# Local-attention stack: softmax probabilities scaled before their transposes, and z computed in transposed form

**Profile.** One profiled execution on the slowest core, in us unless ns is written; L12 is line 12 of the kernel. 1 busy time (PEld: TensorE's weight loads), 2 busy tenths in 40 slices (PEclk: granted clock), 3 DMA queues, 4 the chain that ended last, 5 costly groups with the idle time before them and its releaser, 6 DMA issues.

```text
span 2750.5 us, 70345 instructions
## 1 busy us (share of the span) xinstructions
PE 2518.7 (92%) x27016; PEld 2016.2 (73%) x27016; DVE 1975.0 (72%) x3380; ACT 1715.8 (62%) x4821; POOL 1177.3 (43%) x732
## 2 busy tenths in 40 slices
PE   6899999999699997999989998999968999999997
PEld 5677877777577776777767776777757778778775
DVE  7788878888466665666656665666668888788884
ACT  4677778777555554555545554555536777877875
POOL 7888777888400001000010000000049888778882
PEclk8999999999999999999999999999979999999999
DMA  5111111111100000000000000000001111111111
GB/s 132 31 30 36 29 35 32 32 32 35 46 9 8 8 1 14 9 4 8 1 14 9 8 4 10 9 8 8 1 7 32 32 32 33 34 31 40 40 40 26
DMA packets 82205, 65.29 MB, mean 24 GB/s; under 512 B 39389, under 2 KB 64777, under 8 KB 81929
## 3 DMA queue, kind: packets, MB, share of 16 engines
q1 hardware_dynamic: 81929, 61.57, 9.3%
HBM read 10.17 MB, written 2.10 MB: 4 GB/s over the span
## 4 chain that ended last, share of the span: by engine, by line
PE 67%; DVE 11%; issue 8%; ACT 8%; DMA 3%; POOL 2%; SPq 1%; DVEq 0%; POOLq 0%; ACTq 0%
PE ps_z L995 8%; PE ps_qk L962 7%; PE ps_v L981 5%; PE ps_z L344 4%; PE ps_qk L249 3%; PE ps_s L321 3%; PE ps_z L295 3%; PE ps_w L1020 3%; PE ps_t L361 3%; DMA h<-y 3%; PE ps_w L1011 3%; PE ps_v L249 3%; DVE ca_nmax L1278 2%; PE ps_w L1025 2%; PE ps_t L331 2%
## 5 line engine op out<-in xcount | busy, mean ns | idle before, releaser
L855 POOL TENSOR_TENSOR rn<-ss,minus_half 128x16 f32<-128x16 f32 x128 | 377.9, 2952 | 88.5 <-DVE ss L704 80.4
L505 ACT ACTIVATE probs<-ps_s,nmax 128x128 f32<-128x128 f32 x1024 | 364.1, 381 | 41.4 <-DVE nmax L715 40.7
L1147 ACT COPY ca_pt<-ps_t 128x128 f32<-128x128 f32 (+3 forms) x384 | 163.8, 427 | 330.6 <-PE ps_t L981 330.2
L849 POOL TENSOR_TENSOR t<-t 128x1024 f32<-128x1024 f32 x128 | 303.9, 2374 | 75.6 <-DVE t L692 73.2
L995 PE MATMUL ps_z<-ca_pt,va 128*64 128x128 f32 x4608 | 307.2, 278 | 0.0
L1361 POOL TENSOR_SCALAR xn<-x,ca_mv,ca_rstd 128x128 f32<-128x128 f32 x24 | 18.7, 788 | 621.2 <-PE ps_qk L1036 621.2
L962 PE MATMUL ps_qk<-qm 64*128 64x512 f32 (+2 forms) x1152 | 278.0, 367 | 5.8 <-ACT ca_p L1171 5.8
L962 PE MATMUL ps_s<-qm 64*128 64x512 f32 (+2 forms) x1152 | 277.9, 366 | 0.0
L995 PEld LDWEIGHTS ps_z<-ca_pt,va 128*64 128x64 f32 x4608 | 246.3, 136 | 42.2 <-issue 37.5
L644 POOL TENSOR_TENSOR ln_ve<-ln_mv,eps_t 128x4 f32<-128x4 f32 x16 | 3.3, 204 | 629.4 <-DVE ln_mv L628 629.4
L1171 ACT ACTIVATE ca_p<-ps_qk,ca_nmax 128x128 f32<-128x128 f32 (+7 forms) x256 | 190.5, 744 | 114.9 <-DVE ca_nmax L1278 111.8
(11 more groups left out here) (196 smaller groups left out, 6803.3 us busy)
## 6 DMA issues: line engine op xcount, KB each, us to landing
v_mix<-v_cur SPq DMA_DIRECT2D x248, 128.0 KB, 2.4
m_cur<-m_sb SPq DMA_DIRECT2D x32, 256.0 KB, 2.5
h<-y SPq DMA_DIRECT2D x30, 128.0 KB
h<-y SPq DMA_DIRECT2D x30, 127.0 KB
result<-x SPq DMA_DIRECT2D x8, 256.0 KB, 2.6
x<-in_x_in SPq DMA_DIRECT2D x4, 448.0 KB, 7.6
cos_t<-in_rot_cos SPq DMA_DIRECT2D x2, 512.0 KB, 6.4
sin_t<-in_rot_sin SPq DMA_DIRECT2D x2, 512.0 KB, 7.8
```

The source lines that it names most:

```text
L505: e = sc.activation(probs[:, h, :], ps_s[:, P * h:P * h + P], ACT.Exp, bias=nmax[:, v % 2, h:h + 1], accum_out=rsum[:, v % 2, h:h + 1])
L849: g.tensor_tensor(t1[:, s % 2, :, :, :], t1[:, s % 2, :, :, :], t2[:, :, :, :], ALU.add)\
L855: g.tensor_tensor(rn[:, :], ss[:, :], minus_half[:, :], ALU.pow).then_inc(S["powered"], 1)
L1147: sc.copy(ca_pt[:, i % 2, h, GROUP * g:k1, :], ps_t[:, 0:P * (k1 - GROUP * g)])\
```

**Starting point.**

| | before |
|---|---|
| time, median of 3 runs | 2759.46 us (2758.84 to 2761.29) |
| profiled execution: its own time / its span | 2753.93 us / 2750.5 us |
| PE busy | 2518.7 us (92% of the span), 27016 instructions |
| DVE busy | 1975.0 us (72%), 3380 instructions |
| ACT busy | 1715.8 us (62%), 4821 instructions |
| POOL busy | 1177.3 us (43%), 732 instructions |
| 200 to 280 us (stack, pass 0): PE, DVE, ACT, POOL busy | 74.37, 67.08, 60.63, 70.41 of 80 us |
| 640 to 2000 us (mostly the causal attention) | PE 1266.92 of 1360 us, DVE 883.68, POOL 88.35 |
| the costliest group of POOL, L855, power of 128x16 | 128 times, mean 2952 ns |
| chain of waits that ended last, by engine | PE 67%, DVE 11%, issue 8%, ACT 8% |

**Reference program.**

```python
x = x + 0.5 * _L0_ffn_ref(_layernorm(x), ...)    # stack, pass 0
x = x + _L0_attn_ref(_layernorm(x), ...)         # causal attention
x = x + 0.5 * _L0_ffn_ref(_layernorm(x), ...)    # stack, pass 1

def _layer(x, wqkv, qs, ksc, wo, lg, lb, w1, b1, w2, b2):      # DEPTH = 2 of these
    h = shift_token(x)
    q, k, v = split(h @ wqkv)                  # 8 heads of 64
    q, k = rotary_xpos(l2norm(q) * qs, l2norm(k) * ksc)
    attn = softmax(where(mask, -max, q @ k.T)) # 64 queries against 128 keys
    x = x + (attn @ v) @ wo
    h = layernorm(shift_token(x)) * lg + lb
    a, g = split(h @ w1 + b1)
    return x + (a * gelu(g)) @ w2 + b2
```

**Modification.**

- `norm_z` is gone. Instead `norm_probs` multiplies the unit's whole probability tile (128x1024, f32, in SBUF) by the reciprocal row sums, in place, before PE transposes it. It stands ahead of `q_out` in slots with k = 1 and behind it in the others.
- `values` swaps the roles of its operands, so that z comes out transposed; `turn_z` is gone and `z_out` copies directly. It waits for the two halves of the transposed probabilities separately. In slots with k = 2 `z_out` stands ahead of the second four exponentials.
- The clamp of the sums of squares becomes a `tensor_tensor` with a constant tile, and comes behind `add_ffn`.
- `place_tile` makes its small column copies ahead of its wait.
- The statistics of entering tiles, the finishing of leaving tiles and their store move from k = 1 (the store from k = 2) to k = 3.

```diff
         half_ident = sb("half_ident", [P, 2, P], BF16)
         minus_half = sb("minus_half", [P, 2 * HEADS])
         eps_t = sb("eps_t", [P, T])
+        norm_floor = sb("norm_floor", [P, 2 * HEADS])
         spare = sb("spare", [P, 1])
         warm = sb("warm", [P, 2])
...
                     mm.then_inc(S["s_made"], 1)
 
                 def turn_probs(v):
-                    pe.wait_ge(S["exp_done"], U + v + 1)
+                    pe.wait_ge(S["p_normed"], U + v + 1)
                     for g, dst, done in ((0, ps_t, "p_lo_turned"), (1, ps_w, "p_hi_turned")):
                         for j in range(GROUP):
-                            mm = pe.transpose(dst[:, P * j:P * j + P], probs[:, GROUP * g + j, :], ident[:])
+                            mm = pe.transpose(dst[:, P * j:P * j + P], probs[:, slot(GROUP * g + j), :], ident[:])
                         mm.then_inc(S[done], 1)
 
                 def values(v):
                     pe.wait_ge(S["v_ready"], U + v + 1)
                     pe.wait_ge(v_own[b], 16 * (N + m + 1))
                     wait(pe, v_prev[b], 16 * ((NT - 1) * p + m))
-                    pe.wait_ge(S["pt_lo"], U + v + 1)
-                    pe.wait_ge(S["pt_hi"], U + v + 1)
-                    for h in range(HEADS):
+                    for j in range(PAIRS):
+                        if j in (0, PAIRS // 2):
+                            pe.wait_ge(S[("pt_lo", "pt_hi")[2 * j // PAIRS]], U + v + 1)
                         for w in range(2):
-                            mm = pe.matmul(ps_z[W * w:W * w + W, DH * h:DH * h + DH],
-                                           probs_t[:, slot(h), W * w:W * w + W],
-                                           (v_mix, v_cur)[w][:, b, DH * h:DH * h + DH],
-                                           start=True, stop=True, skip_group_check=True)
+                            for r in range(2):
+                                h = 2 * j + r
+                                mm = pe.matmul(ps_z[W * r:W * r + W, P * j + W * w:P * j + W * w + W],
+                                               (v_mix, v_cur)[w][:, b, DH * h:DH * h + DH],
+                                               probs_t[:, h, W * w:W * w + W],
+                                               start=True, stop=True, skip_group_check=True)
                     mm.then_inc(S["z_made"], 1)
-
-                def turn_z(v):
-                    pe.wait_ge(S["z_normed"], U + v + 1)
-                    for j in range(PAIRS):
-                        mm = pe.transpose(ps_z[:, P * j:P * j + P], z_n[:, 2 * j:2 * j + 2, :], ident[:])
-                    mm.then_inc(S["z_turned"], 1)
...
                 if k == 3 and tile(i - 2):
                     widen(i - 2, 0)
                     widen(i - 2, 1)
-                if unit(s - 3):
-                    turn_z(s - 3)
                 if k == 3 and tile(i - 2):
                     widen(i - 2, 2)
...
 
             def place_tile(i):
 
-                act.wait_ge(S["turned_in"], N + i + 1)
                 wait(act, S["h_ready"], N + i)
                 par, src = i % 2, ps_w[:, :].rearrange("p (b t) -> p b t", b=B)
+                if i % T:
+                    for part in (h_lo, h_hi):
+                        sc.copy(part[W:P, par, :, 0], part[W:P, 1 - par, :, P])
+                act.wait_ge(S["turned_in"], N + i + 1)
+                if i % T == 0:
+                    for part in (h_lo, h_hi):
+                        sc.activation(part[W:P, par, :, 0], src[W:P, :, 0], ACT.Copy, scale=0.0)
                 sc.copy(h_hi[0:W, par, :, 0:P], src[0:W]).then_inc(S["h_hi"], 1)
-                sc.copy(h_hi[W:P, par, :, 1:P + 1], src[W:P])
-                for part in (h_lo, h_hi):
-                    if i % T:
-                        e = sc.copy(part[W:P, par, :, 0], part[W:P, 1 - par, :, P])
-                    else:
-                        e = sc.activation(part[W:P, par, :, 0], src[W:P, :, 0], ACT.Copy, scale=0.0)
-                e.then_inc(S["h_hi"], 1)
+                sc.copy(h_hi[W:P, par, :, 1:P + 1], src[W:P]).then_inc(S["h_hi"], 1)
 
             def split_rest():
...
                 def exponentials(v, half):
                     if half == 0:
                         act.wait_ge(S["max_ready"], U + v + 1)
+                        wait(act, S["p_hi_turned"], U + v)
                         wait(act, S["inverted"], U + v - 1)
                     for h in range(GROUP * half, GROUP * half + GROUP):
...
                                   bias=b1_col[0:HROWS[j], m // T, 1, j:j + 1]).then_inc(S["gelu_done"], 1)
 
                 def z_out(v):
-                    act.wait_ge(S["z_turned"], U + v + 1)
+                    act.wait_ge(S["z_made"], U + v + 1)
                     sc.copy(z_t[:, :, :], ps_z[:, :].rearrange("p (j t) -> p j t", j=PAIRS))\
                       .then_inc(S["z_ready"], 1)
...
                     hidden_out(i - 2)
                 if k == 2 and tile(i + 1):
                     place_tile(i + 1)
+                if k == 2 and unit(s - 3):
+                    z_out(s - 3)
                 if unit(s - 2):
                     exponentials(s - 2, 1)
...
 
                 def invert(u):
                     dve.wait_ge(S["exp_done"], U + u + 1)
-                    wait(dve, S["z_normed"], U + u)
+                    wait(dve, S["p_normed"], U + u)
                     v.reciprocal(rinv[:, :], rsum[:, u % 2, :]).then_inc(S["inverted"], 1)
...
                     wait(dve, S["powered"], U + s)
                     v.tensor_reduce(ss[:, :], sq[:, :, :, :].rearrange("p c h d -> p (c h) d"),
                                     AX.X, ALU.add).then_inc(S["summed"], 1)
+
+                def clamp():
                     dve.wait_ge(S["summed"], U + s + 1)
-                    v.tensor_scalar(ss[:, :], ss[:, :], NORM_FLOOR, None, ALU.max).then_inc(S["clamped"], 1)
+                    v.tensor_tensor(ss[:, :], ss[:, :], norm_floor[:, :], ALU.max).then_inc(S["clamped"], 1)
 
                 def add_attention(u):
...
                     v.tensor_reduce(nmax[:, u % 2, :], ps_s[:, :].rearrange("p (h c) -> p h c", h=HEADS),
                                     AX.X, ALU.max, negate=True).then_inc(S["max_ready"], 1)
 
-                def norm_z(u):
-                    dve.wait_ge(S["z_made"], U + u + 1)
+                def norm_probs(u):
                     dve.wait_ge(S["inverted"], U + u + 1)
-                    wait(dve, S["z_turned"], U + u)
-                    r = rinv[:, :].rearrange("p (r j) -> p j r", r=2).unsqueeze(3)
-                    v.tensor_tensor(z_n[:, :, :].rearrange("p (j r) d -> p j r d", r=2),
-                                    ps_z[:, :].rearrange("p (j r d) -> p j r d", r=2, d=DH),
-                                    r.broadcast_to([P, PAIRS, 2, DH]), ALU.mult).then_inc(S["z_normed"], 1)
+                    v.tensor_tensor(probs[:, :, :], probs[:, :, :], rinv[:, :].unsqueeze(2).broadcast_to([P, HEADS, P]),
+                                    ALU.mult).then_inc(S["p_normed"], 1)
 
                 def hidden_stats(m):
                     dve.wait_ge(S["h2_copied"], h2_count(p, m))
...
                         for b in range(B):
                             st = v.bn_stats(ca_stat[:, b, t, :], x[:, b, t, :])
                         st.then_inc(S["ca_stats"], 1)
+
+                def leave_stats(m):
+                    t = into(m)
+                    if p == 0:
                         dve.wait_ge(S["ca_stats"], t + 1)
                         for b in range(B):
...
                     continue
                 if unit(s - 3):
                     invert(s - 3)
+                    if k == 1:
+                        norm_probs(s - 3)
                 if unit(s - 2):
                     q_out(s - 2)
+                if unit(s - 3) and k != 1:
+                    norm_probs(s - 3)
                 if k == 0 and tile(i - 2):
                     hidden_stats(i - 2)
                 if unit(s):
...
                     row_max(s - 2)
                 if unit(s):
                     rotate_sin()
-                if unit(s - 3):
-                    norm_z(s - 3)
                 if k == 1 and tile(i - 2):
                     hidden_rest(i - 2)
                 if k == 2 and tile(i + 1):
                     place_rest(i + 1)
                 if unit(s):
                     sum_squares()
+                if k == 0 and tile(i - 3):
+                    add_ffn(i - 3)
+                if unit(s):
+                    clamp()
                 if s == 0:
                     if p == 0:
                         dve.wait_ge(x_loaded, 16 * B)
...
                     make_masks(dve)
                 if p == 0 and s == 3:
                     split_w1(dve)
-                if k == 0 and tile(i - 3):
-                    add_ffn(i - 3)
                 if p == 0 and s == NU + 4:
                     heads_rest()
-                if k == 1 and i + 2 < T:
```

(21 more changed lines are left out.)

**Forecast.** PE, busy about 74 of every 80 us, was taken to mostly set the pace. About 3.1 us per tile gave 58 to 99 us over 32 tiles; a net of 60 was taken: 2700 us, range 2665 to 2820.

**Effect.** New time over old: 1.0041, so close to no change.

The changed kernel takes 2770.44 us (median of 7 runs, 2766.82 to 2772.09) against 2758.86 us before (7 runs): ratio 1.0041, 95% interval 1.0029 to 1.0053. It is 0.4% slower; 2700 us was forecast, 70 us too fast.

The account below looks back on a forecast made before the run.

Parts of the forecast that it names:

- TensorE's transposes leave the chain: Stack passes: four z transposes per unit leave PE, 0.66 or 0.44 us each on the chain; 58 to 99 us gained.
- VectorE's product as a small term: Stack passes: the 128x1024 product replacing the 128x512 one adds 0.5 us per unit, 2 us per tile, to DVE.
- paid by the clamp: On DVE: a clamp no longer behind POOL, where it took 1.57 us, saves about as much as the product adds.
- The net of 60 us: Whole kernel: gain taken as left after DVE's added work and delayed exponentials, giving 2700 us.
- part of the gain: Row maxima behind norm_probs delay the exponentials and eat some of the gain; no size given.
- The rival that was named: POOL's 2.9 us power holds norm_probs: 6 us per tile lost against 3 gained, about 2840 us; slower side's chance 0.37.

**Why the prediction was wrong.**

**The main cause.** Two costs ate the gain. First, the store of a leaving tile, moved to the last of a tile's four slots (k = 3) in pass 1, blocks a DMA queue: it waits there for a finish that now comes at the end of that slot, ahead of the copies that the next tile's normalisation needs. Issuing the store one slot later, and nothing else, takes the changed kernel from 2770.4 to 2739.8 us, and five tiles near the end of pass 1 from about 48 to about 41.8 us each. Second, scaling the probabilities takes VectorE 1.22 us per unit where scaling z took 0.69, and it stands ahead of the row maxima that ScalarE waits for; this cancels what TensorE saves. With the store late and the product cut to half the heads (the other half stays unscaled), so that VectorE has the old amount of that work, the kernel takes 2691.1 us, 49 us less.

**The sum in parts**, each from ratios to the kernel before (2759 us). Moving the tile work to slot 3, with the old z and the store out of the way (2736.0 us), brings -0.79% (-22 us). The new z with half of the product comes to -1.55% (-43 us), the other half of the product to +1.8% (+49 us), and the store in the slot k = 3 to +0.96% (+26 us). Together that is +0.4%, or 11 us. Each ratio is uncertain by about 0.1 to 0.2%, up to 5 us, and a difference of two of them by somewhat more.

**TensorE's transposes leave the chain: right in kind, sized too high.** The four transposes of z took 0.44 to 0.66 us per unit there, and TensorE's busy time fell by 6.5 us in four tiles. That was to be worth 58 to 99 us. With VectorE's work for it held at the old size the kernel gained 43 us, and with the product down to one column 47 us. Both figures also hold the clamp and ScalarE's new order, which were not run by themselves.

**The step that failed: VectorE's product as a small term.** I had 0.5 us per unit, 2 us per tile, on VectorE, and that size was right: 1.22 against 0.69 us. I then let it be paid by the clamp, from one row of 1.57 us. The clamp did not pay: from 200 to 520 us its mean was 627 ns before and 805 ns after, because in its form with two tensors it still ends with GpSimd's addition, just as before. With no such offset, VectorE's 2 us per tile fall on an engine that was the next limit. The second half of the product costs 49 us, more than the 43 us that the rest of the new z won. The net of 60 us had been given without a sum.

The path was partly foreseen: the row maxima now come behind the product and delay the exponentials, which was to eat "part of the gain". With the late store, ScalarE's idle time before the exponentials was 38.4 us with the old z, 76.4 us with the new one, and 44.6 us with half the product. Whether the order alone (maxima ahead of the product) would free it was not run.

Before, VectorE had waits to spare: in four tiles (313 to 481 us) it waited 5.4 us for z and 4.1 us for scores. Afterwards these are gone, and ScalarE and TensorE wait for VectorE instead. TensorE's longest waits in those four tiles after (total us, times, longest):

```profile
PE ps_qk L382 <- DVE t L689: 3.2, 4, 0.8
PE ps_s L313 <- DVE q_t L674: 3.2, 8, 0.5
PE ps_t L288 <- DVE h_lo L664: 3.1, 4, 1.0
```

The two together, the unpaid product and its place ahead of the maxima, ate all of the gain and not a part.

**The term that was missing: the queue.** The prediction did not look at the moves of tile work to slot k = 3 at all. They are two effects of opposite sign. Taken alone on the old kernel they give tiles that enter 41.4 instead of 43.1 us, but with the store as written the kernel took 2769.2 us; with the store one slot later, 2736.0 us. The store was harmless in its old place (k = 2, the finish in k = 1), since the queue came to it when the finish was done. What had to be read was the order of the queue, not the duration of any instruction.

**The rival that was named: not what happened.** I feared that GpSimd's power of 2.9 us would hold the product back, for 2840 us. (Its own terms, 3 us per tile over 32 tiles, give about 2855 us, and both lie above the stated range, which ended at 2820 us although the slower side had a chance of 0.37; and 3.28 against 2.95 us is a hold of 0.33 us, not 0.4.) It does not happen. In the trace after, 83 of 128 products began while that power ran, and they took 1.22 us. That the kernel is slower all the same is no success of this rival. GpSimd and VectorE, one case (start us, us), GpSimd:

```profile
301.67 2.91 POOL L864 TENSOR_TENSOR rn<-ss,minus_half 128x16 f32<-128x16 f32 x1 [1.74 <-DVE ss L703]
304.66 1.91 POOL L868 TENSOR_TENSOR t<-t,rn 128x1024 f32<-128x1024 f32 x1
307.30 2.40 POOL L858 TENSOR_TENSOR t<-t 128x1024 f32<-128x1024 f32 x1 [0.73 <-DVE t L689]
```

and VectorE:

```profile
302.34 1.22 DVE L719 TENSOR_TENSOR probs<-probs,rinv 128x1024 f32<-128x1024 f32 x1
...
308.38 1.35 DVE L703 TENSOR_TENSOR ss<-ss,norm_floor 128x16 f32<-128x16 f32 x1
```

The product at 302.34 runs inside the power untouched; the clamp at 308.38 ends at 309.73, just after GpSimd's addition (309.70). The same product can be held, though, namely by GpSimd's scaling of q and k. GpSimd, then VectorE:

```profile
689.58 1.90 POOL L868 TENSOR_TENSOR t<-t,rn 128x1024 f32<-128x1024 f32 x1
```

```profile
690.57 1.99 DVE L719 TENSOR_TENSOR probs<-probs,rinv 128x1024 f32<-128x1024 f32 x1
```

It began with 0.91 us of the scaling left and took 0.77 us more than its 1.22. The Trainium skill, SBUF — State Buffer, section "Who interferes with whom", says that an instruction with two SBUF inputs contends with a GpSimd instruction that reads SBUF, and that whoever starts first has the shared ports for its whole instruction. The addition and the scaling agree with that; the power does not.

**What to carry to other kernels.**

When an instruction in a DMA queue is moved, look at what stands behind it in that queue and when its own wait will end: the store had nobody waiting for it, but its new place cost 26 to 31 us, and 33 to 38 us on the kernel with the old z. When work is taken from the leading engine and given to the second one, sum up both engines before and after over a stretch of steady tiles; here PE at 161.7 and VectorE at 136.1 of 168 us looked far apart, and 7.4 us more on VectorE already ate 6.5 us less on PE. And a change of several parts can hide a gain: the moves of tile work by themselves, with the store out of the way, are worth 0.8%.

**What the runs showed of the hardware.**

- GpSimd held VectorE by what it did, not by how long it took. Behind GpSimd's addition of 128x1024 (2.4 us), all 64 clamps that began during it ended 0.02 to 0.05 us after it; the clamp takes 0.17 us alone and took 1.43 us on average there. Behind its scaling of 128x1024 (1.9 us), the ten products that began with more than 0.3 us of it left took 1.46 to 2.11 us. During its power of 128x16 (2.9 us) the same product took 1.21 to 1.23 us, 83 times.
- VectorE's product held GpSimd too. Where GpSimd's addition of 128x4 began just after a product, it took 1.19 to 1.28 us instead of 0.20; with half the product 0.65 to 0.75 us, and with one column of each head 0.21 to 0.23 us.
- A clamp with two SBUF inputs was held as the one-input form was: of that form, 75 began during GpSimd's addition and ended 0.02 to 0.12 us after it. Giving it a constant tile got it out of nothing.
- TensorE's granted clock fell to 0.93 on average in the stretch of long tiles, where TensorE was busy 176 of 209 us, and was 1.00 with the store moved. In one tile, after TensorE had stood for 5.4 us waiting for y, windows of the changed kernel read:

```profile
2628.00:2634.00 6.00, 5.81 (x57) 5.69 (x58) 3.60 (x5) 3.38 (x17) 5.66 (x6) 0.64 0.00 0
2634.00:2640.00 6.00, 6.00 (x70) 5.04 (x69) 5.49 (x9) 2.89 (x5) 4.83 (x2) 1.00 0.20 44
```

  A mean of 0.64 over 6 us is mostly the level of 1.2 GHz, if only the two levels of 1.2 and 2.4 GHz occur. The tile is 6.7 us longer, of which the late copies make 5.9 (7.0 against 1.0 us behind the value copy); the 0.8 us left may be the clock, which no run separates.
